# Zero-padded expert matrices and rewritten instruction lists in a two-layer decoder kernel

## The diff under test

First, w1 and w3 are padded with zeros from 704 to 768 columns and w2 from 704 to 768 rows before they are handed to the kernel, and every special case of the last block goes. The views w1, w3 and w2 of `w_area` take the new width, and VectorE's four instructions for part "2" become two, as ScalarE's two become one:

```diff
-FR = F - (FT - 1) * P
+FP = FT * P
-        EW = 2 * KT * F + FT * D
+        EW = 2 * KT * FP + FT * D
...
-            for dst, src in ((w1[slot], w1_d), (w3[slot], w3_d)):
+            for dst, src in ((w1[slot], w1_d), (w3[slot], w3_d), (w2[slot], w2_d)):
-            sp.dma_start(w2[slot][:, 0:FT - 1, :], w2_d[bass.ds(e, 1), 0:main].rearrange("o (k p) n -> p (o k) n", p=P)).then_inc(w_in[slot], 16)
-            sp.dma_start(w2[slot][0:FR, FT - 1, :], w2_d[bass.ds(e, 1), main:F].rearrange("o p n -> p (o n)")).then_inc(w_in[slot], 16)
-                        if part == "2":
-                            nc.scalar.activation(sg[k % 2][:, 0, :], gate[:, 0, :], ACT.Tanh, scale=0.5)
-                            nc.scalar.activation(sg[k % 2][0:FR, 1, :], gate[0:FR, 1, :], ACT.Tanh, scale=0.5).then_inc(moe_tanh, 1)
-                        else:
-                            nc.scalar.activation(sg[k % 2][:, :, :], gate, ACT.Tanh, scale=0.5).then_inc(moe_tanh, 1)
+                        nc.scalar.activation(sg[k % 2][:, :, :], gate, ACT.Tanh, scale=0.5).then_inc(moe_tanh, 1)
...
-                            pe.wait_ge(w_in[slot], 64 * slot_loads(n))
+                            pe.wait_ge(w_in[slot], 48 * slot_loads(n))
-                                out = halves(b)[0:width(j), c, s, :]
-                                last = product(out, [(wx[:, kt, j * P:j * P + width(j)], xeT[h][:, kt, :]) for kt in range(KT)])
+                                out = halves(b)[:, c, s, :]
+                                last = product(out, [(wx[:, kt, tok(j)], xeT[h][:, kt, :]) for kt in range(KT)])
-                        product(b[:, 0:D], [(hT[h][0:width(j), j, :], w2[slot][0:width(j), j, :]) for j in range(FT)]).then_inc(done, 1)
+                        product(b[:, 0:D], [(hT[h][:, j, :], w2[slot][:, j, :]) for j in range(FT)]).then_inc(done, 1)
```

Second, the four lists are written anew. They hold the same entries (1001 for TensorE) in another order and, for TensorE, in other banks. One line of `PE_ORDER` for the look of it:

```diff
-md.13@4 mg.0.14@6 mg.1.14@1 mg.2.14@3 mx.15@6 mg.0.15@0 mg.1.15@3 mg.2.15@2 md.14@1 md.15@3
+mg.2.14@2 md.13@7 mg.0.15@5 mg.1.15@4 mg.2.15@0 md.14@3 md.15@7
```

More of the change, by code:

```diff
@@ L54 @@
 PE_ORDER = """
[L55 to L86, removed]
@@ new lines @@
+0:o.y4@6 2:qkv0.r5@7 1:tq@3 0:p.y5@46 0:p.y6@10 1:quant@3 0:o.y5@0 0:o.y6@4 0:p.y7@65 2:qkv0.r6@2 2:s.a2@7651 0:o.y7@0 2:qkv0.r7@2 0:outy@07 1:tf@4
+2:qkv0.v0@1 1:ffn@3 2:qkv0.v1@6 2:qkv0.v2@4 2:s.a4@6103 2:qkv0.v3@7 1:t1@5 2:p.a2@64 1:qkv1.0@1 1:qkv1.1@4 2:p.a3@23 2:load.c@0 1:qkv1.v@7 2:s.a6@3061
+2:o.a2@2 2:p.a4@47 2:o.a3@5 1:tl.q@7 1:tl.k@4 2:p.a5@30 2:s.a0@1526 1:linkv@3 2:o.a4@1 2:p.a6@07 2:o.a5@1 1:lin.0@4053 2:p.a7@67 2:o.a6@1 2:p.a0@46
+1:lin.1@2705 2:o.a7@3 2:o.a0@6 2:p.a1@27 1:lout@40 2:o.a1@1 1:to@64 2:out0@7 1:tp@4 1:out1@4 2:tx@2 2:qkvx.0@5 2:qkvx.1@0 1:ty@3 2:qkvx.2@6 2:qkvx.3@2
```

321 lines of the change are left out of this document (168 added, 153 removed).

## What the kernel has to compute

```
x = ln(x + attention0(x))        # 16 heads of 64, windows of 128, rotary positions, w_out
x = ln(x + cross0(x, ctx))       # 16 heads of 64 on the context, biases
x = ln(x + ternary_ffn(x))       # Hadamard, 4-bit rounding of x, ternary weight
x = ln(x + linear_attention(x))  # elu features, causal running sum
x = ln(x + cross1(x, ctx))       # 16 heads of 16, two masks
x = ln(x + experts(x))           # 8 experts, each on its own 32 tokens of every sequence

# experts(): x as [8 sequences, 8 experts, 32 tokens, 256]
gate = einsum('becd,edf->becf', x, w1)     # w1, w3: [8, 256, 704]
up   = einsum('becd,edf->becf', x, w3)
out  = einsum('becf,efd->becd', silu(gate) * up, w2)   # w2: [8, 704, 256]
```

## The kernel as it stood

| | us |
|---|---|
| runs | 1340.91, 1340.95, 1347.63 |
| profiled execution | 1341.51 |
| its span, first to last instruction | 1339.7 |
| TensorE busy | 1285.6 (96%) |
| VectorE busy | 861.7 (64%) |
| ScalarE busy | 683.1 (51%) |
| GpSimd busy | 390.1 (29%) |
| DMA queue of SP | 11.8% of the 16 engines' span |

### Profiler output for the unedited kernel

How to read it: one execution, slowest core, us unless ns; L and a number is a source line. 1 busy time by engine, 2 the same in 40 slices (tenths; PEclk the granted TensorE clock), 3 DMA queues, 4 the chain that set the end, 5 groups by cost and what they waited for, 6 DMA issues and landing times.

```text
span 1339.7 us, 27349 instructions
## 1 busy us (share of the span) xinstructions
PE 1285.6 (96%) x10024; PEld 966.1 (72%) x10024; DVE 861.7 (64%) x2790; ACT 683.1 (51%) x2010; POOL 390.1 (29%) x548
## 2 busy tenths in 40 slices
...
PEclk9999999999999999999999999999999999999999
...
DMA packets 38932, 53.32 MB, mean 40 GB/s; under 512 B 4560, under 2 KB 29456, under 8 KB 38800
## 3 DMA queue, kind: packets, MB, share of 16 engines
q1 hardware_dynamic: 38800, 51.57, 11.8%
...
...
## 4 chain that ended last, share of the span: by engine, by line
PE 88%; DVE 7%; issue 1%; DMA 1%; ACT 1%; SPq 1%; POOL 0%; DVEq 0%; POOLq 0%; ACTq 0%
PE bank L1273 50%; PE bank L1388 11%; PE bank L1409 7%; PE bank L1348 5%; PE bank L1361 3%; PE bank L1371 3%; PE bank L1403 2%; PE bank L1267 2%; DVE p_ring L1118 1%; PE bank L1490 1%; PE bank L1504 1%; PE bank L1476 1%; DVE o_area L1198 1%; DMA w_area<-in_w 1%; PE bank L1496 1%
## 5 line engine op out<-in xcount | busy, mean ns | idle before, releaser
L1273 PE MATMUL bank<-xT,w_area 128*128 128x256 f32 (+2 forms) x1536 | 285.0, 332 | 5.4 <-ACT xT L872 4.7
L818 POOL TENSOR_SCALAR p_ring<-p_ring,rowinv 128x128 f32<-128x128 f32 (+1 forms) x256 | 201.8, 799 | 302.0 <-DVE rowinv L1130 302.0
L932 ACT ACTIVATE pt_area<-bank 128x512 f32<-128x512 f32 (+1 forms) x384 | 192.8, 560 | 148.8 <-PE bank L1388 148.3
L1273 PEld LDWEIGHTS bank<-xT,w_area 128*128 128x128 f32 (+1 forms) x1536 | 228.7, 187 | 40.2 <-issue 14.8
L1388 PE MATMUL bank<-ident_s,p_ring 128*128 128x128 f32 x1408 | 190.4, 278 | 4.7 <-DVE negmax L1118 1.8
L1388 PEld LDWEIGHTS bank<-ident_s,p_ring 128*128 128x128 f32 x1408 | 155.7, 141 | 48.6 <-issue 38.9
L1273 PE MATMUL bank<-w_area,o_area 128*128 128x256 f32 x704 | 161.2, 383 | 3.5 <-DVE o_area L1144 1.8
L1273 PEld LDWEIGHTS bank<-w_area,o_area 128*128 128x128 f32 x704 | 130.2, 190 | 27.4 <-issue 10.6
L919 ACT ACTIVATE p_ring<-bank,negmax 128x256 f32<-128x256 f32 x256 | 117.8, 484 | 36.2 <-DVE negmax L1108 36.2
L917 ACT ACTIVATE p_ring<-p_ring,negmax 128x128 f32<-128x128 f32 (+1 forms) x256 | 112.8, 447 | 34.7 <-DVE negmax L1118 34.4
L854 POOL TENSOR_SCALAR var_e<-mv 128x2 f32<-128x2 f32 x40 | 9.1, 227 | 400.4 <-DVE mv L1031 400.4
(11 more groups left out here) (153 smaller groups left out, 1882.7 us busy)
## 6 DMA issues: line engine op xcount, KB each, us to landing
w_area<-in_w SPq DMA_DIRECT2D x26, 704.0 KB, 5.7
w_area<-in_w SPq DMA_DIRECT2D x13, 640.0 KB, 6.9
...
x_by_expert<-xb SPq DMA_DIRECT2D x32, 64.0 KB, 1.7
...
```

What stands on the lines that cost most here:

```text
L818: last = nc.gpsimd.tensor_scalar(p_ring[:, p, i, 0, 0:keys], p_ring[:, p, i, 0, 0:keys], rowinv[:, c, i, 0:1], None, ALU.mult)
L932: nc.scalar.activation(pt[:, slot, i, 0:cols], b[:, 0:cols], ACT.Copy).then_inc(done, 1)
L1273: last = mm(out, lhsT, rhs, start=(i == 0), stop=(i == len(pairs) - 1))
```

## Timing with the edit

New time over old: 0.9826, so faster.

The changed kernel takes 1318.82 us (median of 7 runs, 1317.01 to 1324.59) against 1341.42 us in the same comparison: a ratio of 0.9826, 95% interval 0.9804 to 0.9847, 22.6 us less. The forecast was 1322.2 us in a range of 1309 to 1333. Three executions lay far outside all others and are in no median here: one of `fill_even` (1834 us, its profiled one) and two of the kernel before beside `fill_fix` (2620 and 4301 us).

The account below looks back on a forecast made before the run. The prediction took TensorE, busy for 1285.6 of 1339.7 us, to bound the kernel. Its terms gave 1341.5 - 10.6 (padding) - 4.8 (lists, shape) - 3.4 (lists, waits) = 1322.7 us, 1322.2 as median, range 1309 to 1333.

Parts of the forecast that it names:

- Padding, 10.6 us: Expert runs on TensorE: whole blocks remove 59 changes of array shape, saving 10.6 us, bounds 8.3 to 11.5.
- The weights at no cost: Expert weight loads grow 9% but start 1.79 us earlier: cost nothing, or 3.5 us if the cover is gone.
- The lists' 30 changes of shape, 4.8 us: TensorE's new order has 434 changes of array shape against 464, saving 4.8 us, 4.2 to 6.3 by the bounds.
- The lists' waits, 3.4 us: TensorE's waits under the new lists: 6.9 us go, 3.5 us come, net 3.4 gained; bounds 12 gained to 4 lost.
- New or longer: TensorE waits expected to appear or grow with the new lists, 3.5 us in sum; tl.q's wait for v_area 1 us.
- `t1` of sequence 0: With two o pieces less ahead of it, up to 2 us of a layer norm show; taken as 2 us.
- `7:tx`: Loses the eight transposes of 6:to between itself and 7:out0, so a wait grows by 0.5 us.
- The sign that busy time falls by less than the span: Profile after: TensorE's busy time falls by less than the span, since changes of shape were counted as busy in part.
- The sum: Whole kernel: 1341.5 - 10.6 - 4.8 - 3.4 = 1322.7 us, 1322.2 as median of the runs, a saving of 1.4%.
- More waits go: Rival: the lists spare more TensorE waits than followed, 12 us instead of 3.4, 1313.6 us; chance 0.14 for below 1315.
- Half price: Rival: a change of shape is worth half, 7.7 us, 1329.9 us; chance 0.19, shared with waits that rise a little.
- Does not come through: Rival: TensorE's saved time turns into waiting for other engines or weights, waits growing some 12 us, 1337.6 us; chance 0.07.

Follow-up runs that it names:

- fill_even: Changed kernel with m:qkvy.k moved behind m:out1 and m:qkvy.v behind n:tx for sequences n = 2, 4, 6 (m the sequence before), into TensorE's waits; 1311.6 us.
- fill_fix: Changed kernel with independent projection pieces (qkvy, qkvx) moved into TensorE's waits for sequences 1 to 6, all computation kept; 1306.86 us.
- fill_704: fill_fix with expert matrices of 704 features again instead of the padded ones; 1315.46 us.
- lists_only: Kernel before with the new lists, but matrices still of 704 features; 1327.53 us, ratio 0.9890.
- pad_only: Kernel before with the padded matrices (768 features) and the old lists; 1338.55 us, ratio 0.9969.
- pad_moe: pad_only with the new order of the last eight expert pieces, md.i ahead of mg.1 of the next piece; 1336.67 us.
- f1_late: Changed kernel with f1 of sequences 2, 5 and 6 put behind s.a7 of the next sequence again in VectorE's list; 1327.36 us.
- md_rows: Changed kernel with the sixth block of md in only 64 of the padded rows, 30 more changes of shape; 1322.79 us.

## Afterwards

### Why the prediction was right, point by point

- **Padding, 10.6 us: right in mechanism, a little large.** Measured 8.6 on full clock (`fill_fix` against `fill_704`) and 8.7 from `lists_only` to the changed kernel, near the lower bound of 8.3. The starts say 0.67 to 0.71 us a run instead of 0.72; 0.5 us (`fill_fix`) to 1.6 us (the changed kernel) come back as waits for tokens, which the prediction did not have: it asked only whether the weights would be late.
- **The weights at no cost: right, and for the reason given.** No wait for w_area in the changed kernel, three with 2.4 us in `pad_only`, none again in `pad_moe`.
- **The lists' 30 changes of shape, 4.8 us: fits.** 14.0 us of `lists_only` less 9.5 of waits leave 4.5, or some 6 with the clock set off. This is a difference, not a measurement by itself.
- **The lists' waits, 3.4 us: the step that was mis-sized.** The rows fell by 9.5 us with the lists and stand 7.6 lower in the changed kernel. All the waits that were to go went, with 8.3 us instead of 6.9 (`tf` 1.8 for 1.3, the layer norms other than at `tx` 1.6 for 0.7). What failed most is "New or longer: `tl.q` has lost the transposes `p.a5` ... I take 1": it fell by 2.3, although `p.a5` went from its cover in sequence 5 as well, which the prediction missed. The prediction compared how much of TensorE's work stands between producer and consumer, and took the producer's delay as fixed. `f1_late` shows both halves: 7.1 us with TensorE's new order and f1 behind s.a7, 0.8 with f1 ahead of it. `t1` of sequence 0 was taken at 2 us and waited 0.88, `7:tx` was taken at 0.5 and waited 1.38. The rest of the difference was not traced row by row.
- **No term of the clock: an omission.** "The granted clock is full, 2.4 GHz, in every slice" is true of the page and hid 3.4 us at half clock before. The profiled execution of the changed kernel has 13.6 us of them; its median runs at 0.996 to 0.997 lose 2 us against those at 0.999.
- **The sign that busy time falls by less than the span: it came, by luck.** The reason given, "since the changes of shape were counted as busy in part", is refuted by `fill_704` and `fill_fix`. The span fell by 7.2 us more because TensorE's idle time fell, and the 10.8 us of busy time are what is left after 5.1 us more were lost at half clock.
- **The sum.** From before to `lists_only` 14.0, from there to the changed kernel 8.7: this adds up to the measured 22.6 by construction and proves nothing by itself. Taken the other way, the padding comes first with 3.0 and the lists bring 19.7. Forecast 18.8. By the first way, padding 1.9 too much, waits some 6 too little, so the two errors partly cancel.
- **The rivals.** "More waits go" is the direction in which it missed, with half to seven tenths of its size. "Half price" is refuted by `md_rows` and `fill_704`. "Does not come through" is what `pad_only` did, with waits for weights and tokens and, more than these, half clock: its median gains 3.0 us, its runs at 0.998 to 0.999 up to some 6, and on top of the new lists the padding was worth 8.7.
